# A pre-norm attention and mixture-of-experts layer: relative values by products on chip, and a new order of heads and slots

## The chip, the cores and the metric

One Trainium2 chip, all 8 of its cores, each working on its own 4 of the 32 sequences (no traffic between cores). The metric is the device time of one execution in microseconds, of the slowest core.

## The reference

One layer over x of 32 x 256 x 128, in float32. First, attention with 16 heads of 8 channels and relative positions clipped to 64 on either side:

```
q, k, v = split(layernorm(x) @ W_qkv + b_qkv);  q = q / sqrt(8)
dist  = clip(j - i, -64, 64) + 64
score = q @ k.T + einsum(q_i, rel_emb_k[dist[i, j]])
p     = softmax(score)
ctx   = p @ v + einsum(p_ij, rel_emb_v[dist[i, j]])
x     = x + ctx @ W_out + b_out
```

Then a mixture of 8 experts of width 256, all of them computed for every token: `silu(h @ w0[e]) * (h @ w1[e]) @ wo[e]`, weighted by a softmax over the two largest of 8 gate logits, with h the layer norm of x, and added to x.

## The kernel before

A core holds 4 sequences (b) of 256 tokens, two chunks (c) of 128. The program is one list of 100 slots, and every engine walks this list in its own order, waiting on semaphores for what another has to deliver. A slot of the first 64 is one head of one sequence, all 256 queries: unit u is 8 heads, n the head in it.

What one slot does. TensorE forms the scores of head n (`scores`, line 573, two products of 32 rows by 256 columns) and, for the unit after, the products of queries with the relative keys (`rel_logits`, line 557, two of 192 columns). VectorE takes the latter to SBUF (`take_l`, line 1094); SyncE's queue stores them to DRAM (lscr) and reads them back with a pitch one element off (`store_l`, `load_bias`), which turns offsets into keys and gives the tile bias. VectorE adds scores and bias, negates and takes the minimum (`head_logits`, line 1145); ScalarE takes the exponentials (line 955).

What becomes of the probabilities, one unit later. TensorE transposes them (`transposes`, line 583, four of 128 columns), ScalarE brings them to SBUF (line 930), and `context` multiplies them with the values (line 613, 32 output rows each, four heads next to each other in the array). For the relative values, the probabilities go to DRAM as well (`store_p`, pscr) and come back skewed so that columns are offsets (`load_prel`, prel): 4 heads at a time. These are transposed (`band_transposes`, line 596), copied by ScalarE (line 961) and multiplied with the value table (line 617). What lies beyond 64 positions is summed apart: GpSimd masks it (line 457), VectorE sums it (`tails`, line 1157), and GpSimd multiplies it with the last table row.

The chain of a sequence (statistics, normalisation, projection, four stacks of queries and keys, values; later the context's transposes, output projection, second norm, gate) is spread over the slots by the tables PRE and POST, at half slots.

The experts run from slot 33 on. A half is one of an expert's two hidden products (`hidden`, lines 641 to 643: six products of 256 columns, as the operands are split in a high and a low part); FILL, a list written out by hand, says how many halves each slot has (31 of 64 fall in slots 33 to 63). `spread` copies an expert's weights over the partitions (line 656), GpSimd multiplies them in (line 496) between VectorE's two steps (`silu`, line 1243, and `gated`, line 1250), and `output` (line 669) sums all 8 experts in one PSUM bank, with wo as weights and 256 tokens moving; the sum is transposed back at the end of a sequence (`st_done`).

A float32 product is two records in the trace; a transpose and a product of the split operands are one. In slots below 33 with n = 0 or 4, two products without a use are put in (`st_busy`, line 741). The weights w0 and w1 come in slots 3 and 10, in one piece each, and are split by GpSimd.

## Time and profile before

| what | value |
|---|---|
| median of 3 runs | 344.41 us (337.33 to 352.15) |
| the profiled execution's own time | 341.22 us |
| its span, slowest core (core 0) | 339.4 us |
| spans of the other cores | 320.7 to 334.6 us |
| mean granted TensorE clock of core 0 | 0.834 |
| busy: PE, VectorE, ScalarE, GpSimd | 295.5, 180.2, 163.4, 92.1 us |
| DMA | 53.48 MB, 158 GB/s over the span |

The span is the time from the first to the last instruction of the core that took longest, and the own time is what was measured for that execution as a whole. The granted clock is the share of full speed that TensorE was allowed: 1.0 is 2.4 GHz, 0.5 is 1.2 GHz. A busy TensorE says only that products were under way, not at which of the two levels.

### The profile page before, as it was taken

The page shows a single profiled execution, that of the slowest core. Times are in us where ns is not written, and L with a number is a line of the kernel's source. Part 1 is how long each engine was busy: PE and PEld are TensorE (multiplying, and loading weights), DVE is VectorE, ACT ScalarE, POOL GpSimd, SP SyncE. Part 2 cuts the span into 40 slices and gives each one's busy share as a digit, 9 for nine tenths or more (in the row PEclk, how much of TensorE's full clock was granted, in tenths as well). Part 3 has the DMA queues.
Part 4 walks back from the last instruction along what each step waited for, and adds up shares of the span by engine and source line. Part 5 has one row for each costly group of instructions (what it writes and reads, how often), then busy time and mean ns, then how long its engine had stood idle before and what let it go on. Part 6 is the DMA issues. An engine that isn't in the chain of part 4 may idle for free.

```text
span 339.4 us, 5886 instructions; the slowest of 8 cores (320.7 to 339.4 us)
## 1 busy us (share of the span) xinstructions
PE 295.5 (87%) x1939; PEld 219.3 (65%) x1939; DVE 180.2 (53%) x590; ACT 163.4 (48%) x383; POOL 92.1 (27%) x108
## 2 busy tenths in 40 slices
PE   5753740999899898999999999999999999889995
PEld 1442530666566665668677877777787778678884
DVE  1663751436353685732465675765567632475442
ACT  1232420547355556434365654666666755333331
POOL 3510155035101302010231151213414323134351
PEclk9975555569658998575599995999999999989999
DMA  6469999999959998890656682779895340000000
GB/s 154 142 186 211 134 244 224 185 335 194 236 149 253 229 229 268 219 274 0 189 153 188 154 263 80 183 175 202 225 197 157 82 136 15 2 3 0 9 9 15
DMA packets 77230, 53.48 MB, mean 158 GB/s; under 512 B 4480, under 2 KB 76416, under 8 KB 77200
## 3 DMA queue, kind: packets, MB, share of 16 engines
q1 hardware_dynamic: 77200, 53.11, 63.9%
q8 instruction: 16, 0.26, 0.3%
q14 instruction: 14, 0.11, 0.1%
HBM read 25.84 MB, written 27.26 MB: 156 GB/s over the span
## 4 chain that ended last, share of the span: by engine, by line
PE 65%; DMA 19%; DVE 6%; issue 3%; SPq 3%; ACT 2%; POOL 1%; POOLq 0%; DVEq 0%; ACTq 0%
PE pt_b L583 10%; DMA pscr<-prob 8%; PE o_b L669 7%; PE h_b L641 6%; DMA prel<-pscr 5%; PE s_b L573 5%; PE rt_b L596 4%; PE pv_b L613 4%; PE h_b L642 3%; PE h_b L643 3%; PE lx_b L557 3%; PE o_b L557 3%; DMA bias<-lscr 2%; DMA small_sb<-small 2%; PE rt_b L656 2%
## 5 line engine op out<-in xcount | busy, mean ns | idle before, releaser
L496 POOL TENSOR_TENSOR ffn<-ffn,we 128x512 f32<-128x512 f32 x32 | 40.9, 1277 | 102.6 <-DVE ffn L1243 102.6
L955 ACT ACTIVATE prob<-sneg,nmax 128x256 f32<-128x256 f32 x128 | 57.4, 499 | 8.1 <-DVE nmax L1145 8.1
L1145 DVE CUSTOM_DVE_ANT_0 sneg<-s_b,bias 128x256 f32<-128x256 f32 x96 | 36.8, 421 | 39.2 <-PE s_b L573 24.5
L930 ACT ACTIVATE pT<-pt_b 128x512 f32<-128x512 f32 x64 | 38.0, 594 | 30.8 <-PE pv_b L617 22.0
L961 ACT ACTIVATE rT<-rt_b 128x256 f32<-128x256 f32 x64 | 24.6, 384 | 57.6 <-PE rt_b L596 56.9
L583 PE MATMUL pt_b<-small_sb,prob 128*128 128x128 f32 x256 | 49.4, 324 | 0.4 <-ACT pT L930 0.3
L596 PE MATMUL rt_b<-small_sb,prel 128*128 128x128 f32 x128 | 28.9, 312 | 15.7 <-DMA prel<-pscr 15.5
L457 POOL TENSOR_TENSOR far<-prob,small_sb 128x256 f32<-128x256 f32 x32 | 19.8, 640 | 82.0 <-ACT prob L955 82.0
L583 PEld LDWEIGHTS pt_b<-small_sb,prob 128*128 128x128 f32 x256 | 32.1, 161 | 9.9 <-issue 3.9
L641 PE MATMUL h_b<-xw_hi,w_hi 128*128 128x256 f32 x100 | 36.3, 363 | 0.0
L669 PE MATMUL o_b<-ffn,wo_sb 128*128 128x256 f32 x128 | 34.5, 395 | 0.2 <-DVE ffn L1250 0.2
L596 PEld LDWEIGHTS rt_b<-small_sb,prel 128*128 128x128 f32 x128 | 16.8, 155 | 20.8 <-issue 18.0
L642 PE MATMUL h_b<-xw_lo,w_hi 128*128 128x256 f32 x100 | 29.9, 299 | 0.0
L643 PE MATMUL h_b<-xw_hi,w_lo 128*128 128x256 f32 x100 | 29.8, 298 | 0.0
L1094 DVE COPY lrow<-o_b 128x384 f32<-128x384 f32 x33 | 18.4, 557 | 20.3 <-PE o_b L557 19.7
L573 PE MATMUL s_b<-qk 32*128 32x256 f32 x96 | 27.2, 368 | 1.3 <-DVE qk L1067 1.3
L557 PE MATMUL o_b<-ek,qk 32*128 32x192 f32 x68 | 20.0, 383 | 7.4 <-DVE lrow L1094 7.3
L1243 DVE SCALAR_TENSOR_TENSOR ffn<-ffn,h_b 128x512 f32<-128x512 f32 x26 | 17.7, 681 | 14.5 <-ACT ffn L913 14.5
L669 PEld LDWEIGHTS o_b<-ffn,wo_sb 128*128 128x128 f32 x128 | 23.0, 198 | 2.6 <-DVE ffn L1250 0.6
L641 PEld LDWEIGHTS h_b<-xw_hi,w_hi 128*128 128x128 f32 x100 | 20.5, 205 | 5.1 <-issue 1.4
L557 PEld LDWEIGHTS o_b<-ek,qk 32*128 32x128 f32 x68 | 13.6, 248 | 15.1 <-DVE lrow L1094 9.2
L573 PEld LDWEIGHTS s_b<-qk 32*128 32x128 f32 x96 | 17.0, 219 | 8.8 <-issue 8.3
(195 smaller groups left out, 525.6 us busy)
## 6 DMA issues: line engine op xcount, KB each, us to landing
lscr<-lrow SPq DMA_DIRECT2D x32, 384.0 KB, 5.6
bias<-lscr SPq DMA_DIRECT2D x32, 384.0 KB, 5.5
pscr<-prob SPq DMA_DIRECT2D x32, 384.0 KB, 7.2
prel<-pscr SPq DMA_DIRECT2D x32, 256.0 KB, 4.5
ffn<-w SPq DMA_DIRECT2D x2, 1024.0 KB, 10.0
lscr<-pT SPq DMA_DIRECT2D x4, 256.0 KB, 6.7
resid<-x SPq DMA_DIRECT2D x4, 128.0 KB, 6.8
out<-resid SPq DMA_DIRECT2D x4, 128.0 KB, 1.8
```

Source lines behind the costliest of these rows:

```text
L496: gp_.tensor_tensor(t_, t_, we[:, j % 2, :].unsqueeze(1).to_broadcast([P, NM, S]), ALU.mult).then_inc(s_agw, 1)
L557: last = mm(o[:, WIN * c:WIN * c + WIN], qk[rows, b % 2, g, 0, P * c:P * c + P], ek[rows, c, :], start=True, stop=True)
L573: last = mm(score_bank(slot)[:, S * c:S * c + S], qk[rows, b % 2, g, 0, P * c:P * c + P], qk[rows, b % 2, g, 1, :], start=True, stop=True)
L583: last = tr(PT[:, S * kc + P * c:S * kc + P * c + P], prob[:, v % 2, c, n, P * kc:P * kc + P], ident)
L596: last = tr(RT[:, P * c:P * c + P], prel[:, c, n, :], ident)
L641: mm(o_m, w01_hi[:, i, e, cols], xw_hi[:, b % 2, :], start=True, stop=False)
L642: mm(o_m, w01_hi[:, i, e, cols], xw_lo[:, b % 2, :], start=False, stop=False)
L643: last = mm(o_m, w01_lo[:, i, e, cols], xw_hi[:, b % 2, :], start=False, stop=True)
L669: last = mm(OB[:, 0:S], wo_sb[:, e, m, :], act_of[j % RING][:, S * m:S * m + S], start=(e == 0 and m == 0), stop=(e == NE - 1 and m == NM ...
L930: f(pT[:, hp, :, :], PT[:, :].rearrange("p (c s) -> p c s", c=NC), ACT.Copy).then_inc(s_pt, 1)
L955: f(prob[:, u % 2, c, n, :], sneg[:, n % 2, c, :], ACT.Exp, bias=nmax[:, n % 2, c:c + 1], scale=-1.0).then_inc(s_exp, 1)
L1145: V.tensor_tensor_reduce(out=sneg[:, n % 2, c, :], in0=score_bank(UH * u + n)[:, S * c:S * c + S], in1=bias[:, c, n, :], scale=-1.0, scala ...
```

## The change

What it does:

- **Slots.** A slot of the first 64 is now two heads (n and n + 4 of a group of 8) and one chunk of 128 queries; a unit w is one chunk with all 16 heads, 8 slots. Scores, bias, exponentials and transposes keep their number and shape. The logits are formed 6 slots ahead (LEAD), and each pair of slots makes one store and one load of 384 KB. VectorE copies the logits of even slots, ScalarE those of odd ones.
- **Order.** In a slot, TensorE waits for the score bank (two slots back) and for the one logit bank to be emptied, then does the two score products and behind them the two logit products; then a hidden half, the chain, the transposes of the slot before, and what is left.
- **Relative values on chip.** pscr, prel, band transposes, far masks, tails and their GpSimd and VectorE work go. In their place `value_products`: for each group of 8 queries, the transposed probabilities of all heads (16 x 8 columns) are multiplied with a table of shifted value rows (evt, 64 columns: 8 queries x 8 channels); of the 64 rows only those of a query's own are wanted, so `own_rows` on VectorE multiplies with a mask, and a product with a selection matrix (rsel) adds the rest up in `context`. That is 24 products of 128 columns, 64 output rows each, and 48 products of 128 columns in the context, a unit.
- **Experts.** One half in each slot from 26 to 89. `output` takes the activations as weights and 128 columns of wo as moving operand, per token chunk (four products in place of two); `add_expert` on VectorE multiplies by the gate weight and adds to the residual, two instructions an expert. spread, the pick product, GpSimd's multiplication, the gate weights' transposes and the final transposes go.
- **Start.** Three loads are issued from ScalarE's queue, and a first piece of the small constants (134 columns) goes ahead of the rest. The products without a use in the slots go. w0 and w1 are loaded in slots 2 and 9 and split in four pieces each; wo comes in slot 14.

The core of the diff (after's loops; what is left out follows from the list):

```diff
-UH, HU = 8, 4
-UB = H // UH
-NU = NB * UB
+SL = 8
+NU = NB * NC
+NS = SL * NU
+LEAD = 6
...
-FFN_SLOT = 33
-FILL = [1, 1, 1, 1, 1, 1, 0, 1, 1, 1, 1, 2, 0, 2, ...]
-BUSY = (9, 0, 10, 0, 2)
+EV_AT = (9, 10)
+CTX_AT = (11, 12)
+LOAD_SLOT = (2, 9)
+FFN_SLOT = 26
+SLOT_OF = {h: FFN_SLOT + h for h in range(2 * NJ)}
...
+            def scores_and_logits(s):
+                x_ = s + LEAD
+                if s < NS:
+                    stacks_ready(s)
+                    if s >= 2:
+                        pe.wait_ge(s_ttr, 2 * (s - 1))
+                    else:
+                        logits_taken(2 + s)
+                if x_ < NS:
+                    stacks_ready(x_)
+                    logits_taken(x_ - 1 if x_ > LEAD else LEAD - 2)
+                if s < NS:
+                    for i in range(2):
+                        last = scores(s, i)
+                    last.then_inc(s_s, 1)
+                if x_ < NS:
+                    for i in range(2):
+                        last = rel_logits(x_, i, RB)
+                    last.then_inc(s_l_ps, 1)
...
+            def value_products(w, half):
+                c = w % NC
+                free(gx_taken)
+                pe.wait_ge(s_pt, SL * (w + 1))
...
+                for a in range(4):
+                    terms = [ev_terms(c, 2 * (4 * half + a) + par) for par in range(2)]
+                    for k in range(len(terms[0])):
+                        for par in range(2):
+                            t = 2 * (4 * half + a) + par
+                            kc, at = terms[par][k]
+                            last = mm(GX[64 * par:64 * par + 64, P * a:P * a + P], evt[:, c, at, :],
+                                      pT[:, w % 2, kc, :, 8 * t:8 * t + 8], start=(k == 0),
+                                      stop=(k == len(terms[0]) - 1))
...
+                for g in (2 * part, 2 * part + 1):
+                    for kc in range(NC):
+                        for m in range(4):
+                            mm(GX[32 * m:32 * m + 32, P * g:P * g + P], val[:, b % 2, kc, 4 * g + m, :],
+                               pT[:, w % 2, kc, 4 * g + m, :], start=(kc == 0), stop=False)
+                    for m in range(4):
+                        last = mm(GX[32 * m:32 * m + 32, P * g:P * g + P], rsel[:, :], mown[:, :, 4 * g + m, :],
+                                  start=False, stop=True)
...
             for slot in range(SLOTS):
-                u, n, v = at(slot)
-                st_scores(slot, u, n, v)
-                st_transposes(slot, u, n, v)
-                st_context(slot, u, n, v)
-                st_rel(slot, u, n, v)
-                chain(2 * slot)
-                st_ffn(slot, u, n, v)
-                st_band(slot, u, n, v)
-                st_busy(slot, u, n, v)
-                st_done(slot, u, n, v)
+                scores_and_logits(slot)
+                for h in HALVES.get(slot, []):
+                    hidden(*divmod(h, 2))
...
+                chain(2 * slot)
+                if 1 <= slot <= NS:
+                    transposes(slot - 1)
                 chain(2 * slot + 1)
+                if slot in EV:
+                    value_products(*EV[slot])
+                if slot in CTX:
+                    context(*CTX[slot])
+                for h in HALVES.get(slot, []):
+                    for k in WO_AFTER.get(h, []):
+                        output(k)
```

On VectorE a slot is `head_logits`, `add_expert` of the expert before, `take_logits` (even slots), the chain, `silu` (even) or `gated` (odd), the chain, `own_rows`; on ScalarE it is `take_logits` (odd slots), the exponentials, the tanh, the chain, the transposed probabilities of the slot before, the chain, the context.

## Rows read from the trace of the kernel before

**Rows 1.** The chain that ended last: start, us, what held the end
```profile
1.21 6.58 DMA small_sb<-small
...
23.61 8.03 DMA bias<-lscr
...
41.12 10.41 DMA pscr<-prob
51.95 6.99 DMA prel<-pscr
```
**Rows 2.** DMA issues by line: count, KB each, median us to landing
```profile
bias<-lscr SPq DMA_DIRECT2D x32, 384.0 KB, 5.5
pscr<-prob SPq DMA_DIRECT2D x32, 384.0 KB, 7.2
prel<-pscr SPq DMA_DIRECT2D x32, 256.0 KB, 4.5
```
**Rows 3.** Stretches: length; busy PE, PEld, DVE, ACT, POOL; clock, DMA share, GB/s
```profile
31.80:138.60 106.80, 85.25 (x500) 58.31 (x500) 56.43 (x208) 51.89 (x121) 26.92 (x29) 0.69 0.97 226
138.60:265.60 127.00, 124.56 (x879) 94.75 (x878) 76.93 (x265) 74.17 (x181) 30.95 (x38) 0.86 0.69 174
...
152.00:164.00 12.00, 12.00 (x48) 9.89 (x49) 5.28 (x15) 5.58 (x13) 1.27 (x1) 0.50 0.06 15
170.00:178.00 8.00, 8.00 (x52) 6.23 (x52) 5.30 (x17) 5.31 (x14) 3.00 (x4) 1.00 0.60 159
```
**Rows 4.** The score products alone (line 573) in one of those stretches
```profile
220.00:265.00 45.00, 6.47 (x26) 3.80 (x26) 1.00 0.83 184
```
**Rows 5.** Timeline of PE at the full level: start, us, products
```profile
224.42 0.49 PE L573 MATMUL s_b<-qk 32*128 32x256 f32 x2
224.84 0.66 PE L583 MATMUL pt_b<-small_sb,prob 128*128 128x128 f32 x4
225.43 0.35 PE L557 MATMUL lx_b<-ek,qk 32*128 32x192 f32 x1
...
225.82 0.39 PE L641 MATMUL h_b<-xw_hi,w_hi 128*128 128x256 f32 x1
...
226.64 1.03 PE L669 MATMUL o_b<-ffn,wo_sb 128*128 128x256 f32 x4
227.50 0.38 PE L596 MATMUL rt_b<-small_sb,prel 128*128 128x128 f32 x2
...
228.83 1.07 PE L613 MATMUL pv_b<-pT,val 128*32 128x256 f32 x16
229.72 0.62 PE L617 MATMUL pv_b<-rT,ev 128*32 128x128 f32 x16
230.27 0.46 PE L557 MATMUL lx_b<-ek,qk 32*128 32x192 f32 x2
```
**Rows 6.** Timeline of PE at the half level
```profile
155.35 1.11 PE L583 MATMUL pt_b<-small_sb,prob 128*128 128x128 f32 x4
...
166.13 1.94 PE L613 MATMUL pv_b<-pT,val 128*32 128x256 f32 x16
```
**Rows 7.** Groups by line and form: busy us, mean ns of one
```profile
L955 ACT ACTIVATE prob<-sneg,nmax 128x256 f32<-128x256 f32 x128 | 57.4, 499 | 8.1 <-DVE nmax L1145 8.1
...
L930 ACT ACTIVATE pT<-pt_b 128x512 f32<-128x512 f32 x64 | 38.0, 594 | 30.8 <-PE pv_b L617 22.0 <-PE pt_b L583 8.7
L1145 DVE CUSTOM_DVE_ANT_0 sneg<-s_b,bias 128x256 f32<-128x256 f32 x96 | 36.8, 421 | 39.2 <-PE s_b L573 24.5 <-issue 9.4 <-DMA bias<-lscr 5.2
...
L1094 DVE COPY lrow<-o_b 128x384 f32<-128x384 f32 x33 | 18.4, 557 | 20.3 <-PE o_b L557 19.7
...
L1250 DVE TENSOR_TENSOR ffn<-ffn,h_b 128x512 f32<-128x512 f32 x24 | 16.4, 682 | 5.3 <-POOL ffn L496 5.3
```
**Rows 8.** Timeline of the last stage, after the last scores
```profile
312.85 0.38 PE L656 MATMUL rt_b<-ws,pick 16*128 16x256 f32 x1
...
315.65 0.38 PE L656 MATMUL rt_b<-ws,pick 16*128 16x256 f32 x1
...
332.43 0.28 PE L643 MATMUL pt_b<-xw_hi,w_lo 128*128 128x256 f32 x1
```

More of the change, by code:

```diff
@@ L43 @@
 PITCH = WIN + P
+BW = WIN + 2 * R
 VS = 32
@@ new lines, in _ @@
+                    if hs in ROWS_T:
+                        add_bout(ROWS_T[hs])
+                if slot == 1:
+                    gp_.wait_ge(s_evw, 16)
+                    gp_.wait_ge(s_small, 16)
+                    value_rows(0)
+                if slot == 0:
+                    own_queries()
+                if slot == 2:
+                    value_rows(1)
+                    gp_.wait_ge(s_bout, 1)
+                    add_bout(0)
+                for i in range(2):
+                    if LOAD_SLOT[i] + 1 < slot <= LOAD_SLOT[i] + 5:
+                        split(i, slot - LOAD_SLOT[i] - 2)
@@ L563, in scores @@
-            def scores(u, n):
-                b, half = divmod(u, UB)
-                g, j = 2 * half + n // 4, n % 4
-                slot = UH * u + n
-                before = [i for i in range(slot) if score_bank(i) is score_bank(slot)]
-                if before:
-                    pe.wait_ge(s_ttr, NC * (before[-1] + 1))
-                rows = slice(32 * j, 32 * j + 32)
-                for c in range(NC):
-                    last = mm(score_bank(slot)[:, S * c:S * c + S], qk[rows, b % 2, g, 0, P * c:P * c + P],
-                              qk[rows, b % 2, g, 1, :], start=True, stop=True)
-                last.then_inc(s_s, 1)
@@ L581, in transposes @@
+            def transposes(s):
+                pe.wait_ge(s_exp, 2 * s + 2)
+                if s > 0:
+                    pe.wait_ge(s_pt, s)
+                else:
+                    logits_taken(5)
                 for kc in range(NC):
[L582 to L583 removed]
+                    for i in range(2):
+                        last = tr(PT[:, S * kc + P * i:S * kc + P * i + P], prob[:, s % 4, i, P * kc:P * kc + P],
@@ L734, in st_scores @@
-            def st_scores(slot, u, n, v):
-                if u < NU:
-                    scores(u, n)
-            def st_busy(slot, u, n, v):
-                if slot < FFN_SLOT:
-                    for _ in range(BUSY[3] if n % HU else BUSY[4]):
-                        mm(H1[:, :], sel[:, 0, :], sel[:, 0:4, :].rearrange("p g m -> p (g m)"), start=True, stop=True)
-            def st_context(slot, u, n, v):
-                if n == 4 and v == 0:
-                    pe.wait_ge(s_stk[2], 2)
-                if n == 4 and 0 <= v < NU:
-                    context(v, 0)
-                if n == 0 and 0 <= v - 1 < NU:
-                    context(v - 1, 1)
@@ L768, in st_pre @@
-            def st_pre(hs):
+            pe.wait_ge(s_selc, 1)
+            stack(0, 0, H0)
+            stack(0, 1, H1)
+            pe.wait_ge(s_ek, 1)
+            pe.wait_ge(s_stk[0], 1)
+            pe.wait_ge(s_stk[1], 1)
+            for n, o in enumerate((RB, PT, SA, SB_)):
+                for i in range(2):
+                    last = rel_logits(n, i, o)
+                last.then_inc(s_l_ps, 1)
+            stack(0, 2, H0)
+            stack(0, 3, H1)
+            values(0)
+            pe.wait_ge(s_stk[2], 1)
@@ L769, in st_pre, with far_out, chain @@
+            def far_out():
+                free(lx_taken)
+                for c in range(NC):
+                    last = mm(LX[:, P * c:P * c + P], farT[:, c, :], wout_sb, start=True, stop=True)
+                last.then_inc(s_far_ps, 1)
+                lx_taken.append((s_bout, 1))
+            def chain(hs):
                 if hs in ROWS_T:
```

1170 lines of the change are left out of this document (464 added, 706 removed).

## The prediction

> **What bounds the kernel now.** I read the chain that ended last first, then the stretches, then TensorE's timeline.
>
> The chain says where time is lost to something other than products [rows 1]: small constants hold the start until 7.8 us, the first bias comes in at 31.6 us (23.61 + 8.03), and then the probabilities' way out and back takes 10.41 + 6.99 us with nothing beside it that ends later. The stores on that way are 32 of 384 KB [rows 2], with as many loads behind them.
>
> The stretches show the rest [rows 3]. From 31.8 to 138.6 us (attention alone, some 31 slots) DMA is at 0.97 and 226 GB/s, PE is busy in 85.25 of 106.80 us, and the granted clock is 0.69. From 138.6 to 265.6 us (attention beside the experts, 33 slots by the code) PE is busy in 124.56 of 127.00 us, so PE is the bound, and the clock is 0.86: 28% of the time at 1.2 GHz, the rest at 2.4. The last 73.8 us are experts and leftovers. The third row is the warning: 12.00 of 12.00 us busy with scores, transposes and hidden products, DMA at 0.06, and still the half level throughout; the fourth is 8 us as busy at the full level. So the products are two kinds of bound: their number, and the level at which they run.
>
> What PE's pieces cost at the full level [rows 5], from the start of one to the start of the next: scores 0.42, transposes 0.59, logits (with the pick product) 0.39, a hidden half 0.82, an output 0.86 us; the context 1.44 (228.83 to 230.27), of it 0.55 for the 16 short records. At the half level the transposes show 1.11 for 0.66 and the value products 1.94 for 1.07 us [rows 5, 6]: a factor of 1.68 to 1.81; I use 1.75.
>
> **The change, step by step.**
>
> *A slot with a hidden half, at the full level.* Between 220 and 265 us there are 26 score products at clock 1.00 [rows 4]: 13 slots in 45.0 us, 3.46 us each. From this I go by differences, per slot:
> - the band pair goes: 0.38 long, 0.3 until the next may start [rows 5]: -0.3. The pick product in every other slot: -0.05.
> - scores and logits stand next to each other. Six hidden products of 256 columns take 0.82, 0.137 each; two score products of as many columns would be 0.27, and are 0.42; two of 192 would be 0.2, and are 0.39. So some 0.17 is lost at each change between products of 32 rows and of 128, and one change of two goes: -0.15 (from 0 to -0.35).
> - value products, new. No row has 64 output rows. The nearest are the 16 records of 32 rows, four abreast, in 0.55 us [rows 5]: 0.034 a record, or 0.137 if one ran alone. 24 products are 48 records a unit: 1.6 us if four abreast (a lower end that 64 rows can't have), 6.6 if none. I take two abreast, since neighbours in the order write different halves: 3.3 us a unit, +0.4 a slot.
> - context: 48 products, 96 records at 0.034: 3.3 us a unit against 2 x 1.44: +0.05.
> - output: 8 short records for 4 long ones with the same columns: between 0 and +0.15; +0.05.
> - hidden: exactly one a slot instead of 14 in 13: -0.06. The chain of sequences is a little denser in these slots: +0.1.
>
> Sum: 3.46 - 0.3 - 0.05 - 0.15 + 0.4 + 0.05 + 0.05 - 0.06 + 0.1 = 3.50. PE's work does not shrink.
>
> Do the others fit in 3.5? VectorE has two reductions (0.42 each, pace 0.78 with their reads), a copy of 0.56 in every second slot, 0.68 for silu or gated, two additions of 128 elements every second slot, and the mask product of 1024 elements twice a unit. By the slope from 384 (0.557) to 512 elements (0.682) an addition is 0.31 and the mask product 1.18 us [rows 7]; 0.3 a slot each. The chains are at most 0.35: VectorE's 76.93 us in 33 slots [rows 3] less reductions, copy and expert steps. Sum 0.78 + 0.28 + 0.68 + 0.3 + 0.3 + 0.35 = 2.7, so it hides, with 0.8 to spare. ScalarE: two exponentials 1.0, transposed probabilities 0.59, half a copy and half a tanh of the same 512 elements 0.6: 2.2 [rows 7]. GpSimd loses its largest jobs; the splits of the weights (now eight pieces in slots 4 to 7 and 11 to 14) stand in its queue ahead of the lower parts of the stacks and cost nothing while these have a slot's slack.
>
> The added wait: TensorE now stands before a slot's scores until the logits of the slot before are copied. Behind it wait the hidden half, the transposes and the output. On even slots the copy comes on VectorE after the reductions, some 1.9 us (0.5 + 0.78 + 0.56) after the scores start; a slot with a hidden half has 2.0 us or more of products by then, so it hides there, and I add 0.1 a slot for where it doesn't.
>
> *Slots 26 to 63: 38.* With 20% of the time's work at the half level (core 0 has 28% of its time there now, and pauses for DMA go): 3.5 x (1 + 0.2 x 0.75) + 0.1 = 4.13; x 38 = 157 us.
>
> *Slots 0 to 25, attention alone.* Without hidden and output, PE needs 3.5 - 0.82 - 0.45 = 2.2 us at the full level and 3.9 at the half level. A floor of 2.4 comes from ScalarE's 1.9 and the wait above. Slots 0 to 8 have neither value nor context products; there the bias decides: 5.5 us to store and 5.5 to load (the store is as large) [rows 2], with 4.5 slots of lead, makes 2.5 a slot; I take 2.7: 24 us. For slots 9 to 25 I take half of them at each level, (2.4 + 3.9) / 2 = 3.15: 54 us. DMA moves 384 KB a slot, 1.7 us at 226 GB/s, and no longer binds. The 17.4 us of the probabilities' way [rows 1] have gone with it; what is late next is PE itself.
>
> *The start.* The first product no longer waits for all of the small constants (7.8 us [rows 1]), but for 134 of 926 columns; the first bias needs one store and one load, behind two margin writes instead of four and eight pieces instead of one. I take 23 us to the first reduction instead of 31.8; bounds 19 and 30.
>
> *Slots 64 to 89, experts alone.* An expert takes 2.80 us [rows 8]; without the pick product (0.3 to the next) and with the new output 2.5: 13 x 2.5 = 32. Leftovers of the last unit: 6.6 of value and context products, 1.5 of transposes: 8. The last sequence's chain (context, projection, norm, gate) must be through by slot 74, at slots of 1.2 us: 5 us of waits. From the last hidden product to the end it is 7.0 us now [rows 8]; without GpSimd's step 5. Sum 50.
>
> *Sum.* 23 + 24 + 54 + 157 + 50 = 308, and 2 around the span (341.22 - 339.4): 310 us beside the profiled 341.22, a ratio of 0.91. The median of the runs is 1% above that execution (344.41), so in its terms 313 us.
>
> **The rivals.**
>
> *A: the clock stays down (slower).* The half level outlasts fully busy stretches (third row of [rows 3]); it was left before the fourth, behind the context products that begin at 166.13 [rows 6]. The change takes out the filling products and leaves slots of mostly scores, logits and transposes, with PE waiting in them. Against it: 4 of 8 slots now hold value or context products. Price: slots 9 to 25 all at 3.9 (+12) and 60% of the mixed slots' work at the half level, 3.5 x 1.45 + 0.1 = 5.18, x 38 = 197 (+40): 365 us. It decides from 45% of the mixed work on: 4.78 x 38 = 182 (+25) and +12 make 350.
> By the Trainium skill, page "TensorE: Matmul & The Clock Gate", Part 4: PE-mode transpose, transposes do not count for the clock as other products do; that agrees with the third row, and would make this rival the likelier the more of a slot is transposes.
>
> *B: the 64-row products don't run abreast.* No row shows that form. Price: another 3.3 us a unit, 8 units, 27 us with the clock: 340. It costs most of the gain.
> The Trainium skill, page "TensorEngine Tiling", Tiling Modes, gives this form two tiles; by it this rival falls, and no run of before shows it.
>
> *C: the new loop binds.* Scores wait for copies, copies stand behind reductions, reductions behind the mask product of 1.2 us. If this shows 0.5 us in each of 64 slots: 345, no change. For it: every slot passes through all three engines in turn, and VectorE's spare time of 0.8 us is less than the mask product. Against it: PE had only 2.4 us idle in 127 in the mixed stretch [rows 3], with VectorE's share much the same.
>
> *D: the clock comes up early.* 26 slots at 2.5 (-13), mixed ones with 3% at half (3.68, -17): 283.
>
> **How the numbers follow.** Forecast 0.52, A 0.14, B 0.12, C 0.12, D 0.10. The forecast's own range is 297 to 331: the first reduction at 19 or 30 us, and the level in a quarter of the slots one way or the other. The range for all reaches from D's side (286) over B and C to the point where A decides (350); A's far side and most of D are left out. Faster by over 2% (about what a measurement of this kernel can tell from no change; below 337.5): the forecast, D, and 0.06 of B and C, 0.68. Within 2%: the rest of B and C less 0.02, 0.16. Slower: A and that 0.02, 0.16.
>
> **What would show it.** Right: the first reduction near 23 us; no transfer of probabilities; PE busy nearly throughout from slot 26 on, slots of 3.4 to 3.7 us where the clock is 1.0; value products of some 3.3 us a unit; a mean clock of 0.8 or more. Wrong: gaps of PE ahead of the score products that end with a copy of logits (C); value products of 6 us a unit (B); a mixed stretch below 0.75 of clock (A); a last stage well over 50 us.

## The result, and the profile after

The kernel after takes 305.19 us (median of 10 runs, 301.72 to 308.27) beside 347.36 us for the kernel before in the same series (median of 10, 337.33 to 352.97). In some executions the cores of one die, sometimes of both, show a lower granted clock and the time is some per cent longer, and the ratio, here and in the experiments, leaves these out: it is 0.897 with a 95% interval of 0.888 to 0.906, where the two medians alone would give 0.879. The prediction was 313 us from 344.41, a ratio of 0.91, with a range of 286 to 350. The profiled execution, one of the longer ones, took 308.19 us, with a span of 306.4 us on its slowest core (core 1; the others 292.8 to 302.5).

The stretches of core 1 of the kernel after, cut where the reductions of slots 0, 9, 26, 27 and 63 start (columns as in [rows 3]):

```profile
27.60:60.40 32.80, 17.93 (x89) 13.55 (x90) 12.19 (x51) 15.85 (x34) 17.21 (x23) 0.60 0.64 170
60.40:120.80 60.40, 49.29 (x484) 39.09 (x485) 28.74 (x103) 32.18 (x69) 12.72 (x16) 0.73 0.59 168
120.80:128.30 7.50, 7.50 (x54) 6.62 (x53) 3.99 (x17) 2.35 (x5) 0.00 (x0) 0.53 0.24 70
128.30:257.10 128.80, 121.70 (x1390) 102.87 (x1390) 91.66 (x318) 74.93 (x161) 6.24 (x10) 1.00 0.35 102
257.10:306.40 49.30, 42.71 (x442) 39.98 (x441) 33.68 (x90) 11.67 (x22) 1.65 (x3) 0.99 0.02 7
```

Two things are to be seen. From 128.30 us on the clock is 1.00 and PE is busy in 121.70 of 128.80 us: the mixed stretch is bound by PE at its full level, where before it had 0.86 [rows 3]. That holds for all eight cores after (0.99 or 1.00 from 128 to 255 us); the half level of 120.80 to 128.30 us is core 1's alone. Before, the cores differed: 0.86 on core 0, 0.90 to 0.99 on the others between 139 and 265 us. But in slots 0 to 8 PE is busy in 17.93 of 32.80 us, at DMA 0.64: something is waited for that is neither PE nor a full DMA.

The same cuts in the kernel before (core 0; the reductions of slots 26, 33 and 63):

```profile
120.50:150.20 29.70, 27.08 (x167) 17.98 (x168) 18.42 (x72) 15.31 (x38) 4.05 (x7) 0.76 0.89 250
150.20:265.60 115.40, 113.74 (x813) 87.83 (x813) 70.68 (x241) 68.64 (x168) 29.72 (x36) 0.88 0.67 168
265.60:339.40 73.80, 67.02 (x477) 55.66 (x477) 33.78 (x85) 29.75 (x69) 25.84 (x24) 0.98 0.09 27
```

Laid side by side: to the first reduction 31.8 before, 27.6 after (-4.2); slots 0 to 25 88.7 and 93.2 (+4.5); slots 26 to 62 145.1 and 136.3 (-8.8), with 37 halves of experts done in them instead of some 30; from slot 63 on 73.8 and 49.3 (-24.5). The sum, -33.0, is the difference of the spans. Slots 0 to 25, from which all the probabilities' traffic went, gained nothing; the median over the eight cores is some 87 us before and 89 after.

The chain that ended last, of core 1 of the kernel after, in the first slots (start, us, what):

```profile
22.07 5.42 DMA bias<-lscr
...
32.88 11.15 DMA lscr<-lrow
...
45.07 9.41 DMA lscr<-lrow
...
54.50 3.60 DMA bias<-lscr
```

SyncE's queue at that time:

```profile
32.10 0.67 SPq L315 DMA_DIRECT2D pT<-vscr  x1
32.88 0.52 SPq L292 DMA_DIRECT2D lscr<-lrow  x1
44.05 0.37 SPq L303 DMA_DIRECT2D bias<-lscr  x1
44.46 0.51 SPq L326 DMA_DIRECT2D ffn<-w  x1
45.07 0.53 SPq L292 DMA_DIRECT2D lscr<-lrow  x1
```

Both slow stores stand right behind a load of 1 MB (the value windows at 32.10, w0 at 44.46); over the kernel such a store has a median of 3.8 us. Not all of these loads are new. The kernel before issued w0 and w1 at 34.61 and 65.94 us, one slot later in its list, and wo at 122.58, in slot 26; new in slots 0 to 25 are the value windows, and wo, now at 85.53 us.

```profile
34.61 1.25 SPq L386 DMA_DIRECT2D ffn<-w  x1
...
122.58 0.79 SPq L392 DMA_DIRECT2D wo_sb<-wo  x1
```

The reduction of slot 6 comes 11.15 us after that of slot 5, and that of slot 8 4.9 us after that of slot 7; 5.3 and 5.9 us pass ahead of slots 16 and 20, behind w1 and wo.

A second wait ends at about the same time: the GpSimd timeline shows the value tables ahead of the lower parts of the stacks, and the list of waits shows that PE sat for them.

```profile
41.43 6.19 POOL L377 TENSOR_TENSOR evt<-pT,small_sb 128x1536 f32<-128x1536 f32 x2 [9.34 <-DMA pT<-vscr]
...
48.93 1.26 POOL L366 TENSOR_TENSOR qk_lo<-qk,qk_hi 128x512 fp32r<-128x512 f32 x1
```
```profile
PE lx_b L477 <- POOL qk_lo L366: 9.8, 1, 9.8
```

A mixed slot at the full level, PE's timeline of the kernel after (to be held against [rows 5]):

```profile
209.92 1.97 PE L558 MATMUL gx_b<-pT,evt 128*64 128x128 f32 x32
211.82 0.38 PE L503 MATMUL sa_b<-qk 32*128 32x256 f32 x1
211.82 0.46 PE L496 MATMUL rb_b<-ek,qk 32*128 32x192 f32 x2
212.04 0.28 PE L503 MATMUL sa_b<-qk 32*128 32x256 f32 x1
212.25 0.39 PE L599 MATMUL h_b<-xw_hi,w_hi 128*128 128x256 f32 x1
...
213.58 1.09 PE L558 MATMUL gx_b<-pT,evt 128*64 128x128 f32 x16
214.60 1.16 PE L614 MATMUL lx_b<-wo_sb,ffn 128*128 128x128 f32 x8
```

The 48 value records of a unit take 1.97 + 1.09 = 3.06 us. Scores and logits begin together at 211.82 and make way for the hidden products at 212.25: the four products take 0.43 us, about what the two scores alone took before (0.42).

### The profile page after: what moved, and what is told of

Read it like the earlier page. It is cut to its first block, busy times and chain, and to the rows that moved or that the text cites. A ratio compares the mean times of both kernels' runs of the same rounds, so it can differ in the third digit from the quotient of the medians.

```text
span 306.4 us, 6770 instructions; the slowest of 8 cores (292.8 to 306.4 us)
## 1 busy us (share of the span) xinstructions
PE 253.7 (83%) x2513; PEld 209.6 (68%) x2513; DVE 179.7 (59%) x599; ACT 142.2 (46%) x299; POOL 43.1 (14%) x63
## 4 chain that ended last, share of the span: by engine, by line
PE 60%; DMA 13%; DVE 13%; issue 8%; ACT 4%; SPq 0%; DVEq 0%; ACTq 0%
PE gx_b L558 10%; DMA lscr<-lrow 9%; PE pt_b L541 7%; PE gx_b L575 5%; PE h_b L599 4%; PE lx_b L614 4%; DVE sneg L918 3%; PE gx_b L614 3%; DMA bias<-lscr 3%; PE sb_b L503 3%; PE sa_b L503 3%; PE h_b L601 3%; PE h_b L600 3%; PE gx_b L578 2%; DVE resid L1017 2%
## 5 line engine op out<-in xcount | busy, mean ns | idle before, releaser
L918 DVE CUSTOM_DVE_ANT_0 sneg<-sa_b,bias 128x256 f32<-128x256 f32 x64 | 24.4, 419 | 37.8 <-issue 20.0
L918 DVE CUSTOM_DVE_ANT_0 sneg<-sb_b,bias 128x256 f32<-128x256 f32 x64 | 24.5, 420 | 19.1 <-PE sb_b L503 19.1
L496 PE MATMUL rb_b<-ek,qk 32*128 32x192 f32 x120 | 32.3, 354 | 0.9 <-DVE qk L890 0.9
L503 PE MATMUL sb_b<-qk 32*128 32x256 f32 x64 | 18.3, 371 | 17.3 <-DVE lrow L906 17.3
L558 PE MATMUL gx_b<-pT,evt 128*64 128x128 f32 x384 | 31.1, 324 | 1.4 <-DVE mown L929 0.7
L929 DVE TENSOR_TENSOR mown<-gx_b,own 128x1024 f32<-128x1024 f32 x16 | 19.6, 1223 | 20.7 <-PE gx_b L558 20.7
L558 PEld LDWEIGHTS gx_b<-pT,evt 128*64 128x64 f32 x384 | 26.6, 166 | 5.3 <-issue 2.3
L503 PEld LDWEIGHTS sb_b<-qk 32*128 32x128 f32 x64 | 11.2, 218 | 23.4 <-DVE nmax L918 11.3
L496 PEld LDWEIGHTS rb_b<-ek,qk 32*128 32x128 f32 x120 | 21.0, 218 | 1.4 <-issue 1.1
L575 PE MATMUL gx_b<-pT,val 128*32 128x128 f32 x512 | 20.3, 276 | 0.2 <-DVE mown L929 0.2
L600 PEld LDWEIGHTS h_b<-xw_lo,w_hi 128*128 128x128 f32 x104 | 20.0, 192 | 0.0
```

The lines of the kernel that those rows point to most:

```text
L496: return mm(o[:, WIN * i:WIN * i + WIN], qk[rows, b % 2, g, 0, P * c:P * c + P], ek[rows, c, :], start=True, stop=True)
L503: return mm(SCORE[s % 2][:, S * i:S * i + S], qk[rows, b % 2, g, 0, P * c:P * c + P], qk[rows, b % 2, g, 1, :], start=True, stop=True)
L558: last = mm(GX[64 * par:64 * par + 64, P * a:P * a + P], evt[:, c, at, :], pT[:, w % 2, kc, :, 8 * t:8 * t + 8], start=(k == 0), stop=(k = ...
L575: mm(GX[32 * m:32 * m + 32, P * g:P * g + P], val[:, b % 2, kc, 4 * g + m, :], pT[:, w % 2, kc, 4 * g + m, :], start=(kc == 0), stop=False)
L600: mm(o_m, w01_hi[:, i, e, cols], xw_lo[:, b % 2, :], start=False, stop=False)
L918: V.tensor_tensor_reduce(out=sneg[:, s % 2, i, :], in0=SCORE[s % 2][:, S * i:S * i + S], in1=bias[:, q % 4, 2 * (s % 2) + i, col:col + S], ...
```

## The experiments

All are edits of the kernel after. Where a stretch is given for one of them, it is of the slowest core of its profiled execution (for the halves that begin in slot 33, of core 1, 0.3 us short of the slowest) and cut at the same slots. The experiments fall into three series, and none holds the kernel after itself; the run nearest to it is, in the first (the loads, the tables and the stores from ScalarE), the tables moved, 305.14 us, in the second (the stores from SyncE, the value products, the order of scores), the order swapped, 305.84, and in the third (the rest), the halves from slot 33 on, 306.67. So 305 to 307 us stands for the kernel after in all three.

### The large loads from ScalarE's queue

```diff
-            sp.dma_start(ev_raw, value_windows()).then_inc(s_evw, 16)
...
-                    sp.dma_start(stage.rearrange("p (n h) -> p n h", n=NE),
...
+                if slot == 0:
...
+                    act.dma_start(ev_raw, value_windows()).then_inc(s_evw, 16)
+                if slot in LOAD_SLOT:
...
+                    act.dma_start(stage.rearrange("p (n h) -> p n h", n=NE),
```

(the second margins, wo and the last two x likewise)

> The large loads of the first 20 slots (value windows, w0, w1, wo, x of the last two sequences) and the second margins go out from ScalarE's queue instead of SyncE's, in the same slots; nothing else changes. Theory Q (a bias piece is late because its store and load stand in SyncE's queue behind a load of 1 MB): the waits ahead of slots 8, 16 and 20 (4.9, 5.3 and 5.9 us from one reduction to the next, some 2.1 to 3.6 without them) shrink by 8 to 10 us in all, and the time goes from 305 to about 296 us; the 11 us ahead of slot 6 may stay, as the lower parts of the stacks on GpSimd are as late there. Theory B (the engines of the DMA are full in that stretch, whichever queue the load is in): the holes stay or move, 303 to 307 us.

Measured: 297.16 us (296.65 to 301.2), ratio to the kernel before 0.8805 (0.8714 to 0.8896): 8 us less, as theory Q says. Slots 0 to 25 take 83.6 us (26.2 to 109.8) instead of 93.2 (medians over the eight cores: 81 and 89), and 2.6, 3.7 and 2.2 us pass ahead of slots 8, 16 and 20 instead of 4.9, 5.3 and 5.9. SyncE's queue shows w0 gone from between load and store, and the store of 44.22 through by 48.30; ScalarE's queue issues w0 at 31.44 instead of 44.46.

```profile
30.40 1.50 SPq L292 DMA_DIRECT2D lscr<-lrow  x1
43.75 0.36 SPq L303 DMA_DIRECT2D bias<-lscr  x1
44.22 1.07 SPq L292 DMA_DIRECT2D lscr<-lrow  x1
48.30 0.36 SPq L303 DMA_DIRECT2D bias<-lscr  x1
```

But the third bias load, issued at 29.93 us with both 1 MB loads now beside it in the other queue, held slot 4 back: 7.8 us passed between the reductions of slots 3 and 4, and the row of that line between 25 and 45 us says how long a bias piece took to land:

```profile
DMA to landing us min/median/max: 3.4/7.3/11.3
```

So the holes ahead of slots 8, 16 and 20 shrink as theory Q says, and theory B holds for the stretch up to 44 us, where 2 MB of loads have to pass in any case. The Trainium skill, page "DMA: Bandwidth & Descriptors", Issuing engines are not separate DMA queues, says that transfers run on the same 16 engines and interleave whoever starts them; the 11.3 us agrees. What the other queue gave here was an earlier issue: SyncE reaches w0 only after it has waited for the store ahead of it. That standing in the same queue isn't what makes a store slow, as theory Q has it, is seen below, where w0 and w1 are loaded later.

### GpSimd's tables behind the lower parts, alone and together

```diff
-                if slot == 1:
+                if slot == 0:
+                    own_queries()
+                if slot == 2:
+                    gp_.wait_ge(s_bout, 1)
+                    add_bout(0)
+                if slot == 4:
                     gp_.wait_ge(s_evw, 16)
                     gp_.wait_ge(s_small, 16)
                     value_rows(0)
-                if slot == 0:
-                    own_queries()
-                if slot == 2:
                     value_rows(1)
-                    gp_.wait_ge(s_bout, 1)
-                    add_bout(0)
```

> GpSimd builds both value tables in slot 4 of its list, behind the lower parts of the second sequence's queries and keys, instead of in slots 1 and 2 ahead of them; nothing else changes. Theory G (GpSimd's tables decide the 11 us ahead of slot 6): the hole shrinks from 11 to some 3 to 5 us, and the time is about 298 us. Theory Q (the bias behind the 1 MB load decides, which lands at 49.9 us): TensorE's wait of 9.8 us goes from the stack, but slot 6 starts as late as before, 304 to 306 us.

Measured: 305.14 us (303.17 to 322.71). PE's wait for the lower parts fell from 9.8 to 0.5 us, but 9.6 us still pass ahead of slot 6 (11.15 before), and the time stays; the chain of this kernel passes through the two stores:

```profile
31.32 10.69 DMA lscr<-lrow
...
43.05 8.34 DMA lscr<-lrow
...
51.40 3.59 DMA bias<-lscr
```

Theory G falls: a wait of 9.8 us was worth some 1.6 us in that hole and nothing in the whole, as another ended with it.

> Both edits: the large loads from ScalarE's queue, and GpSimd's tables behind the lower parts. If the hole ahead of slot 6 has two causes that end at about the same time (bias at 49.9 us, lower parts at some 49 us), only this one closes it: slot 6 at 42 to 44 us instead of 49.9, and with the shorter waits ahead of slots 8, 16 and 20 about 288 us. Theory B (full DMA): as with the first edit alone, 296 to 305. If the time saved comes back as TensorE's half level later, 292 to 297 us.

Measured: 298.04 us (297.42 to 301.75). Slot 6 starts at 45.2 us, against 47.2 with the loads alone, and 8.1 us pass ahead of slot 4. The 42 to 44 us for slot 6 and the 288 in all aren't reached: slots 0 to 8 take as long as with the loads alone moved (medians over the cores 28.2 and 28.4 us). Beside the tables moved alone, the same kernel but for the loads, it is 7 us less, so the gain of the loads shows a second time.

### w0 and w1 later

The loads on ScalarE's queue, and

```diff
-LOAD_SLOT = (2, 9)
+LOAD_SLOT = (5, 12)
```

> The loads on ScalarE's queue as in the first experiment, and w0 and w1 loaded in slots 5 and 12 instead of 2 and 9 (their splits move along). With the loads alone 7.8 us pass between slots 3 and 4, as the third logits store takes up to 11.8 us beside 2 MB of loads. Theory B2 (the pieces of a pair share the DMA engines with whatever load is under way, in any queue): the hole ahead of slot 4 shrinks to some 3 to 4 us and 2 to 3 of it come back in slots 5 to 8 and 12 to 16: 1 to 4 us below the loads alone (ratio 0.87 to 0.88). Rival (the value windows alone fill that time, or ScalarE's and VectorE's copies of logits are late there): no change, ratio 0.88.

Measured: 299.14 us (296.49 to 300.28), no gain in time. Its ratio, 0.862 (0.8483 to 0.8756), is lower than the 0.8805 of the loads alone, but the kernel before took 346.72 us in this series and 338.86 in that one. The hole ahead of slot 4 shrank to 3.9 us as theory B2 says, and the same came back: 5.7 us ahead of slot 6, 5.9 ahead of slot 14, 6.9 ahead of slot 16. Slots 0 to 25 took 85.1 us (median over the cores 80.6, beside 81.4 with the loads alone moved). ScalarE's and SyncE's queues at w1 show why:

```profile
64.84 0.45 ACTq L828 DMA_DIRECT2D ffn<-w  x1
```
```profile
65.36 0.52 SPq L292 DMA_DIRECT2D lscr<-lrow  x1
75.55 0.36 SPq L303 DMA_DIRECT2D bias<-lscr  x1
```

The store issued half a microsecond behind w1 kept the bias load behind it waiting for 10.2 us, though w1 stands in the other queue; with both in SyncE's queue it was 9.41 and 11.15. So theory Q's mechanism, the order in one queue, isn't needed, and B2's fits: what counts is the 1 MB that is under way. Wherever it was put among these slots, a bias piece paid for it.

### The traffic put back

```diff
+                if slot % 2 == 1 and slot < NS:
...
+                    for i in range(3):
+                        act.dma_start(junk[slot // 2, i, :, :], wqkv_sb[:, :]).then_inc(s_junk, 16)
```

> Traffic is put back without any wait on it: in every odd slot of the first 64 ScalarE's queue stores three times 192 KB from SBUF to DRAM buffers that nobody reads, 18.9 MB in all (the change took 20.5 MB away). Theory T (the gain of the change is the DMA's relief, DMA share 0.97 before): the time goes most of the way back, to 330 us or more. Theory P (in slots 0 to 25 the change gained nothing, 93.2 us against 88.7, as TensorE at the half level and the holes set the pace; the gain lies in what is left for the end, 46.7 us against 70.8 behind slot 64): the holes grow a little, 305 to 316 us, and the time behind slot 64 stays at 46 to 47 us.

Measured: 326.19 us (321.81 to 327.9), between the 316 of theory P and the 330 of theory T. The trace shows a cost that neither theory had: ScalarE stands in the issue of these stores, with exponentials and copies behind them (ScalarE's timeline; ACTq is its queue).

```profile
138.42 0.33 ACTq L840 DMA_DIRECT2D junk<-wqkv_sb  x1
138.54 0.49 ACT L775 ACTIVATE prob<-sneg,nmax 128x256 f32<-128x256 f32 x1
138.78 2.29 ACTq L840 DMA_DIRECT2D junk<-wqkv_sb  x2
141.11 0.60 ACT L760 ACTIVATE qk<-lx_b 128x512 fp32r<-128x512 f32 x1 [2.07 <-issue]
```

So the same stores were issued by SyncE, behind the bias load, where the kernel before had its own:

```diff
                     load_bias(x_ // 2)
+                if slot % 2 == 1 and slot < NS:
+                    for i in range(3):
+                        sp.dma_start(junk[slot // 2, i, :, :], wqkv_sb[:, :]).then_inc(s_junk, 16)
```

> The same 18.9 MB of stores that nobody reads or waits for, now issued by SyncE behind the bias load of each odd slot, where the kernel before had its probability stores, instead of by ScalarE (which stood in the issue of them up to 2.6 us and was on the chain for it). Theory H (with the stores on ScalarE it was ScalarE's hold that cost the time from slot 26 on): slots 26 to 63 take 136 us again, as without the stores, slots 0 to 25 some 100 to 106, and the time is 311 to 318 us. Theory T (the transfers themselves cost it): 324 us or more, with the loss in both stretches. Theory P (no cost beside full TensorE): 305 to 309 us.

Measured: 319.55 us (316.13 to 319.82), beside 344.82 for the kernel before in that series. Its stretches (slots 0 to 25, 26 to 62; core 7):

```profile
26.90:134.30 107.40, 71.16 (x575) 55.38 (x576) 41.35 (x155) 47.78 (x103) 29.92 (x38) 0.61 0.71 196
134.30:268.60 134.30, 127.26 (x1439) 107.58 (x1438) 95.44 (x333) 77.00 (x165) 6.23 (x10) 0.99 0.68 203
```

The mixed stretch hardly feels 203 GB/s: 134.3 us, and 136.3 without the stores, where core 1 began it at the half level; slots 27 to 62 alone take 130.0 and 128.8. Slots 0 to 25 take 107.4 instead of 93.2: all of the loss of some 14 us is there, at a DMA share of only 0.71, in longer holes (10.4 us ahead of slots 6 and 16, 7.6 ahead of slot 20). Theory H has the place right and the size slightly low (100 to 106 there, 311 to 318 in all expected). So in this kernel the traffic is worth about 14 us, in slots 0 to 25. That these slots gained nothing when it went must have other reasons. The 1 MB loads, worth 8 us there by the first experiment, are one, though only the value windows and wo are new among them; how much the half level takes isn't settled.

### The experts' halves where they began before

```diff
-FFN_SLOT = 26
+FFN_SLOT = 33
```

> The kernel after with the experts' halves in slots 33 to 96 instead of 26 to 89 (where the kernel before began them); nothing else changes. Theory E (the gain behind slot 64, 46.7 us instead of 70.8, comes from the halves that are done by then): seven halves move to the end, +7 x 1.8 = 12 us there (about 59 us), while the attention slots give back 7 x 1.2 = 8 us at the most (more at the half level): 307 to 312 us. Theory X (TensorE is busy in all of it, so the place of a half makes no difference): 304 to 306 us. If the hidden products are what lifts the level at 128 us, the half level lasts some 20 us longer and adds another 8 to 10: 315 to 320 us.

Measured: 306.67 us (306.26 to 311.61), between theory X's 306 and theory E's 307 and within 2 us of the kernel after. Its stretches (slots 26 to 32, 33 to 62, from 63 on; core 1):

```profile
118.50:135.00 16.50, 13.90 (x200) 10.97 (x197) 12.91 (x59) 12.16 (x27) 0.18 (x1) 0.97 0.54 159
135.00:245.20 110.20, 104.17 (x1163) 88.77 (x1164) 77.15 (x262) 62.40 (x134) 6.08 (x10) 0.97 0.35 100
245.20:304.60 59.40, 52.34 (x516) 50.04 (x515) 40.19 (x103) 14.01 (x27) 1.65 (x3) 0.97 0.03 8
```

The end took the 59.4 us that theory E expected, and the slots before it gave all of it back, as theory X has it. The third theory falls: slots 26 to 32 run at 0.97 without a hidden product, so these aren't needed to lift the level. I had read the 24.5 us behind slot 63 as a gain of that stage; most of it is the earlier start of the halves, for which the mixed slots pay. With the halves in the same slots as before, this kernel stands against the one before so: slots 26 to 32 16.5 and 29.7 us, slots 33 to 62 110.2 and 115.4, the end 59.4 and 73.8. That is the fairer account: 13 us in the last attention-only slots, 5 in the mixed ones, 14 at the end. The 13 and the 14 hold on every core (28.3 to 30.5 us against 16.4 to 19.4, 72.1 to 73.8 against 57.8 to 59.4). The 5 don't: this kernel's cores take 108.4 to 110.2 us for slots 33 to 62, and cores 4 and 5 of the kernel before, at 0.99 and 0.97 between 139 and 265 us, took 103.7. A mixed slot has not become cheaper; what changed there is the level of the cores that were low. At the end an expert takes 2.32 us (output products of the kernel after begin at 291.39, 293.71, 296.04 and 298.37 us) instead of 2.80 [rows 8].

### The value products: their order, and without them

```diff
-                for a in range(4):
-                    terms = [ev_terms(c, 2 * (4 * half + a) + par) for par in range(2)]
-                    for k in range(len(terms[0])):
-                        for par in range(2):
+                for par in range(2):
+                    for a in range(4):
+                        terms = [ev_terms(c, 2 * (4 * half + a) + q_) for q_ in range(2)]
+                        for k in range(len(terms[0])):
```

> The value products in another order: first all that write the upper 64 rows of the array's columns, then all of the lower, so that neighbours write the same half; the same 24 products a unit half for half. Theory A (neighbours of 64 rows on different halves run abreast, 0.062 us a record now): a record costs about 0.11 to 0.125 at the full level, the unit's value products 5.5 to 6 us instead of 3.06, and 8 units with part of them at the half level make +20 to +27: 326 to 331 us. Theory O (0.062 is the cost of a record alone): no change, 303 to 307 us.

Measured: 314.52 us (313.22 to 316.21), beside 344.82 for the kernel before. The same 32 records at the full level, PE's timeline:

```profile
210.09 3.33 PE L558 MATMUL gx_b<-pT,evt 128*64 128x128 f32 x32
```

That is 0.104 us a record against 1.97 / 32 = 0.062: they run abreast, as theory A says, but by a factor of 1.7, not 2, and the loss of 9 us is less than half of what I had expected. The new order also lets some neighbours add into the same columns; what that costs isn't separated. Rival B is gone either way: 3.06 us a unit in the kernel after, not 6.6. The Trainium skill, page "TensorEngine Tiling (Array Packing)", Tiling Modes, gives 64 output columns two tiles; the trace agrees.

```diff
-                free(gx_taken)
...
+                return
...
-                    for m in range(4):
-                        last = mm(GX[32 * m:32 * m + 32, P * g:P * g + P], rsel[:, :], mown[:, :, 4 * g + m, :],
-                                  start=False, stop=True)
...
-                if slot in EV:
-                    own_rows(*EV[slot])
```

> Leaves out the relative values altogether: the value products on TensorE, the mask product on VectorE and the selection products in the context; the output lacks the relative part of the values. Their own time by the trace is 3.06 + 0.85 us a unit at the full level, 31 us for 8 units. Theory W (they cost what they take, and TensorE's level is set by other things): mixed slots stay at granted clock 1.00, the time is 270 to 276 us. Theory K (they are long runs of products that lift and hold the clock): without them the full level comes later than 128 us or falls back in the mixed stretch, and the time is 285 us or more.

Measured: 289.74 us (288.18 to 292.76): 15 us less, half of the products' own time. The stretches (slots 0 to 25, then from 26 on in three parts; core 7):

```profile
27.00:115.70 88.70, 59.08 (x394) 43.92 (x394) 35.53 (x149) 47.38 (x103) 29.21 (x37) 0.62 0.64 175
115.70:205.00 89.30, 82.81 (x780) 69.39 (x784) 62.00 (x232) 57.35 (x121) 5.30 (x8) 0.93 0.44 122
205.00:240.70 35.70, 32.66 (x286) 27.84 (x279) 23.08 (x92) 21.01 (x46) 1.65 (x3) 0.90 0.28 82
240.70:288.00 47.30, 41.31 (x362) 39.31 (x361) 31.51 (x88) 11.64 (x22) 1.65 (x3) 0.93 0.02 7
```

The level still rises, on this core at about 128 us as in the kernel after, so it isn't the value products alone that lift it; from 205 us on it is 0.90 to 0.93 (0.85 to 1.00 over the cores between 205 and 240 us) where the kernel after has 1.00. In slots 0 to 25 only 4.5 us are saved, as the holes grow (9.4 us ahead of slot 16, 7.7 ahead of slot 20). The time is on theory K's side. Part of the saving is lost to the level; that part goes to pieces of bias that are late anyway is argued from the holes. How much each takes isn't settled by this run.

### The order of scores and logits

```diff
-                if s < NS:
-                    for i in range(2):
-                        last = scores(s, i)
-                    last.then_inc(s_s, 1)
                 if x_ < NS:
                     for i in range(2):
                         last = rel_logits(x_, i, RB)
                     last.then_inc(s_l_ps, 1)
+                if s < NS:
+                    for i in range(2):
+                        last = scores(s, i)
+                    last.then_inc(s_s, 1)
```

> The two logit products ahead of the slot's two score products, with the same waits ahead of both; nothing else changes. Theory S (the order matters, since the path score, reduction, exponential, transpose is what a slot waits for): each score comes 0.4 us later at the full level and 0.7 at the half; in the 26 attention-only slots that is all on the path, +10 to +18 us, 315 to 323 us in all. Theory N (TensorE is busy or waits for transfers, so the order is worth little): 304 to 309 us.

Measured: 305.84 us (303.25 to 308.43). Theory N: which of the two comes first is worth nothing. The timelines show why: in the kernel after both start at 211.82 us, and in this run's own trace, a little earlier, both at 206.85, so there is no first.

### Filling products, and all together

On top of the loads from ScalarE's queue:

```diff
+FILL = (13, 14, 15, 16, 21, 22, 23, 24)
...
+            def fill(times):
+                free(gx_taken)
+                for _ in range(times):
+                    mm(GX[:, 0:3 * D], ident, wqkv_sb[:, :], start=True, stop=True)
...
+                if slot in FILL:
+                    fill(2)
```

> The loads on ScalarE's queue as in the first experiment, and in slots 13 to 16 and 21 to 24 two filling products without a use (128 by 128 by 384 columns, into the bank of value and context products, which is empty there) behind the transposes. With the loads alone TensorE is at the half level from about 75 to 86 us and from 100 to 116 us. Theory L (the level falls because TensorE waits in these slots): it stays at 1.00 there, slots 22 to 27 take 14 us instead of 21, and the time is 5 to 8 us below that of the loads alone (ratio to the kernel before 0.855 to 0.865 instead of 0.88). Theory D (the level falls all the same, or the filling products stand ahead of what is waited for): 8 slots by two products of 0.33 to 0.65 us, +5 to +10 us (ratio 0.895 to 0.91).

Measured: 297.93 us (294.8 to 299.85), beside 297.16 for the loads alone. The ratios, 0.8612 (0.8538 to 0.8687) and 0.8805, look like a gain, but w0 and w1 later, without filling, had 0.862 in the same series: the difference lies between the series, and no gain in time is shown. The level did what theory L says. First the loads alone, then with the filling products:

```profile
75.00:86.00 11.00, 8.24 (x60) 6.49 (x58) 3.96 (x15) 4.58 (x11) 0.94 (x2) 0.69 0.84 244
...
100.00:116.00 16.00, 15.21 (x92) 12.56 (x91) 8.29 (x33) 6.91 (x15) 1.66 (x3) 0.50 0.44 124
```
```profile
75.00:86.00 11.00, 10.69 (x92) 7.06 (x90) 5.52 (x22) 5.92 (x14) 0.94 (x2) 1.00 0.75 203
...
100.00:116.00 16.00, 14.73 (x125) 10.71 (x123) 10.94 (x42) 8.50 (x19) 1.66 (x3) 1.00 0.48 134
```

Over the eight cores the mean clock is 0.918 to 0.936, and 0.878 to 0.916 with the loads alone. Slots 22 to 26 took 18.3 us instead of 21.2; the 14 expected against 21 were not reached, and slots 13 to 20 took 23.2 us, 23.8 without. That the fillers' own time takes up most of what the clock gives is argued, not shown.

> Loads on ScalarE's queue, w0 and w1 three slots later, and the filling products, together. If the filling keeps the level up (theory L): 286 to 291 us, ratio 0.845 to 0.86; if not (theory D): between the two others, ratio 0.88 to 0.905.

Measured: 299.85 and 301.37 us, with two runs left out as in the result (median of all four 307.4, up to 320.61); theory L's 286 to 291 is not reached. The profiled one, 301.37, shows 8.1 us ahead of slot 16. No combination is clearly faster than the loads on ScalarE's queue alone, about 297 us.

## Why the prediction came out as it did

The time is 2.5% below the forecast (the ratio, 0.897, 1.4% below 0.91) and inside its own range of 297 to 331, and the sum was closer than its terms:

| term | predicted | measured (core 1) |
|---|---|---|
| first reduction | 23 | 27.6 |
| slots 0 to 8 | 24 | 32.8 |
| slots 9 to 25 | 54 | 60.4 |
| slots 26 to 63 | 157 | 138 (120.8 to some 259) |
| slots 64 to the end | 50 | 47 |
| span | 308 | 306.4 |

The first three terms are 20 us too low together, the last two 21 us too high; that they cancel is luck.

- **A slot at the full level: right as a sum, in part by luck.** 3.50 and 0.1 for the wait were predicted; slots 27 to 62 take 128.80 / 36 = 3.58 us at 1.00. The order's saving, "0.15 (from 0 to -0.35)", is 0.38: 0.42 + 0.39 became 0.43. The saving comes from the two pairs running at once, not from one change between kinds of product. A slot's heads stand in row group n mod 4 and those six slots later in n + 2 mod 4, so the pairs use different rows; that this is the cause is argued from the code, since no lead was tried that puts both in one group. The value products, forecast at 3.3 us a unit, are 3.06. What made up for this is a term left out. The 13 slots behind the 3.46 [rows 4] hold only 12 logit products instead of 26, as no unit comes after the last:

```profile
L557 PE MATMUL lx_b<-ek,qk 32*128 32x192 f32 x12 | 2.8, 310 | 0.0
```

  So 6 of 13 slots had logits there, and 31 of 36 have them in slots 27 to 62 of the kernel after; at 0.39 a slot an estimate from these counts is 0.16 us a slot.
- **The level in the mixed slots: mis-sized.** I carried 20% at the half level over from core 0's 28%, which was the highest of the eight cores and read from a stretch that begins two slots ahead of the experts (from slot 33 on it is 24%, at 0.88); after, it is the first 7.5 of 138 us on core 1 and next to nothing on the others. Its 0.2 x 0.75 x 3.5 x 38 = 20 us in the sum, of which some 3 were paid (7.5 - 7.5 / 1.75), is most of the error of 19 us. Rival D had this part right, and rival A is refuted.
- **"The bias decides", at 2.7 a slot, and DMA that "no longer binds": the step that failed.** Slots 0 to 8 took 32.8 us, not 24. I had priced a store and a load by the medians of [rows 2] and not looked at what the new program issues on the same queue between them: margins, value windows and w0, 2.5 MB between 30.87 and 44.46 us. The medians even fell, to 3.8 and 3.6 us, but the two stores behind 1 MB took 11.15 and 9.41; issuing the loads earlier, from another queue, gave 8 us back. Slots 9 to 25 took 60.4 us instead of 54 with the holes ahead of slots 16, 18 and 20 in them; their level, 0.73, was about the half and half assumed. The DMA doesn't bind by its share (0.64), but each piece waits for what is under way.
- **GpSimd: a job left out.** The prediction priced only the splits of the weights, at nothing, and those come behind the lower parts (from 53.56 us on). It was the value tables that stood ahead of them and held PE for 9.8 us, hidden under the late bias piece; moving them alone changed nothing.
- **The added wait and rival C.** From slot 27 on PE idles 7.1 of 128.8 us, 0.2 a slot, not 0.5, and none of its waits there ends with a copy of logits. Rival C's sign does appear ahead of slot 26: there 17.3 us of PE's waits before scores end with such a copy (7.1 of them ahead of slot 1). Where the chain shows such a copy behind a bias load (those of 22.07 and 54.50 us), the reduction ahead of the copy had waited for the bias; that the rest is the same loss and not a second one is argued.
- **The start** was 4.6 us late within its bounds of 19 to 30: the first store and load took 3.45 and 5.42 us one after the other, behind 10 filling products and the stacks.

Where the gain lies, with the halves in the same slots as before (core 0 before, core 1 of that run): 5.6 us at the start, 13 in slots 26 to 32, 5 in slots 33 to 62, 14 at the end, less 3.6 lost in slots 0 to 25, 35 in all. Of the end's 14 the shorter expert gives 16.5 x 0.48 = 8. The 5 are the level of core 0, not a cheaper slot. In slots 0 to 25 the stores put back cost 14 us and the loads moved gave 8; the stores on SyncE's queue cost the mixed slots next to nothing. How the 13 of slots 26 to 32 divide between the traffic, the work that went and the level (0.76 before, 0.97 here) no run separates.

## What to carry to other kernels

When a change frees a busy DMA, list what the new program still issues in that stretch, in the order of each queue: a transfer on which every slot waits is priced by what stands ahead of it and beside it, not by its median. A wait of 10 us in the profile can be worth nothing when another ends with it, so move one alone before counting on it. A stretch that serves as the base of a sum should hold every kind of work that the new one holds; count it first. And when work moves between stages, compare stages with the same work in them; the stage that looks like the gain may only have handed its work on.

## What the runs showed of the hardware

- Two products of 32 rows by 256 columns and two of 32 by 192 began together and took 0.43 us; the two score products alone took 0.42 before [rows 5].
- Records of 128 columns with 64 output rows took 0.062 us when neighbours wrote different halves and 0.104 us when they wrote the same.
- TensorE stayed at granted clock 0.50 in 100 to 116 us of the loads-only kernel while busy in 15.21 of 16.00 us. With filling products in that stretch and ahead of it (PE busy in 10.69 instead of 8.24 of the 11 us from 75 to 86), the clock was 1.00 in both. A busy PE and a PE at its full level are two things.
- Three stores of 192 KB issued by ScalarE held that engine for 0.33 and 2.29 us with its next copy waiting; issued by SyncE they left slots 27 to 62 at 130.0 us, 128.8 without them.
- A store of 384 KB, median 3.8 us, took 9.41 and 11.15 us right behind a load of 1 MB of its own queue, and 10.2 us half a microsecond behind one of the other queue.
